# An attention loop on TensorE: two steps of scores, then two steps of weighted sums

## The edit

The loop over steps goes by two: the scores of steps k + 2 and k + 3 are made, then the weighted sums of steps k and k + 1. The buffers stay as they are.

```diff
+    TOGETHER_STEPS = 2
...
-                for k in range(STEPS):
-                    if k + 1 < STEPS:
-                        if (k + 1) % (QH * KT) == 0:
-                            begin_group(r, (k + 1) // (QH * KT))
-                        scores(r, k + 1)
+                for k in range(0, STEPS, TOGETHER_STEPS):
+                    ahead = k + TOGETHER_STEPS
+                    if ahead < STEPS:
+                        if ahead % (QH * KT) == 0:
+                            begin_group(r, ahead // (QH * KT))
+                        for i in range(TOGETHER_STEPS):
+                            scores(r, ahead + i)
                     elif not last:
                         begin_group(r + 1, 0)
-                        scores(r + 1, 0)
-                    weighted_v(r, k)
+                        for i in range(TOGETHER_STEPS):
+                            scores(r + 1, i)
+                    for i in range(TOGETHER_STEPS):
+                        weighted_v(r, k + i)
 
             begin_group(0, 0)
-            scores(0, 0)
+            for i in range(TOGETHER_STEPS):
+                scores(0, i)
```

## The program it belongs to

```python
q = heads(jnp.einsum('bsh,oh->bso', x, q_weight) * q_dc[:, None, :])
k = heads(jnp.einsum('bsh,oh->bso', x, k_weight) * k_dc[:, None, :])
v = heads(v_flat)
attn = jnp.einsum('bhqd,bhkd->bhqk', q, k) * scale   # B = 2, 16 heads, S = 1024
attn = jax.nn.softmax(attn, axis=-1)
out = jnp.einsum('bhqk,bhkd->bhqd', attn, v)
```

## Baseline

| | before |
|---|---|
| time, median of 3 | 414.32 us |
| span of the profiled execution | 410.5 us |
| TensorE matmuls, busy | 371.9 us (91%) |
| ScalarE, busy | 296.6 us (72%) |
| VectorE, busy | 195.5 us (48%) |
| GpSimd, busy | 82.7 us (20%) |
| time of the profiled execution itself | not listed apart; the three runs are 415.15, 413.95 and 414.32 us |

### Profiler output for the unedited kernel

One profiled execution on the slowest core, in us unless ns is written; L12 is line 12 of the kernel. 1 busy time (PEld: TensorE's weight loads), 2 busy tenths in 40 slices (PEclk: granted clock), 3 DMA queues, 4 the chain that ended last, 5 costly groups with the idle time before them and its releaser, 6 DMA issues.

```text
span 410.5 us, 6148 instructions
## 1 busy us (share of the span) xinstructions
PE 371.9 (91%) x2083; PEld 148.0 (36%) x2083; DVE 195.5 (48%) x295; ACT 296.6 (72%) x359; POOL 82.7 (20%) x65
## 2 busy tenths in 40 slices
PE   0989879867999999999999999999999999998744
PEld 0845764553222222222222222222222222687633
DVE  2979797970042241340340440430431422799993
ACT  1433835525999999999999999999999999102220
POOL 6733494500710000000000000000000000045660
PEclk9999889978999999999999999999999999999987
DMA  7500599526000280370280290190090000000122
GB/s 211 187 1 2 178 135 271 184 96 234 31 10 6 61 115 9 66 103 11 55 111 13 45 121 13 29 138 13 16 149 17 13 1 14 10 6 0 51 78 77
DMA packets 18295, 29.55 MB, mean 72 GB/s; under 512 B 4448, under 2 KB 6368, under 8 KB 17888
## 3 DMA queue, kind: packets, MB, share of 16 engines
q1 hardware_dynamic: 18272, 29.25, 34.2%
HBM read 18.76 MB, written 8.39 MB: 66 GB/s over the span
## 4 chain that ended last, share of the span: by engine, by line
issue 53%; DVE 34%; PE 7%; POOL 2%; DMA 2%; ACT 1%; DVEq 1%; SPq 0%; ACTq 0%; POOLq 0%
DVE fin L853 13%; DVE fin L851 3%; PE ps L951 2%; DMA probs<-in_x_dram 2%; DVE probs L686 2%; DVE stacks L892 1%; POOL diag L441 1%; DVE small L761 1%; DVE attn_T L729 1%; PE ps L987 1%; DVE small L889 1%; DVE stacks L750 1%; DVE parts L730 1%; DVE small L763 1%; DVE stacks L752 1%
## 5 line engine op out<-in xcount | busy, mean ns | idle before, releaser
L616 ACT ACTIVATE probs<-ps 128x1024 f32<-128x1024 f32 (+1 forms) x264 | 248.4, 995 | 5.2 <-PE ps L1091 1.5
L1107 PE MATMUL ps<-probs,v_cur 128*32 128x512 f32 x1024 | 136.4, 605 | 0.9 <-ACT probs L616 0.9
L1091 PE MATMUL ps<-stacks 98*128 98x512 bf16 x512 | 133.7, 382 | 1.8 <-ACT w_skip L509 1.5
L1091 PEld LDWEIGHTS ps<-stacks 98*128 98x128 bf16 x512 | 39.6, 98 | 140.9 <-ACT probs L616 109.8
L851 DVE LOAD_MASK_SELECT fin<-ps x16 | 0.2, 14 | 184.5 <-issue 184.5
L853 DVE RECIPROCAL fin<-fin 128x512 f32<-128x512 f32 x16 | 53.6, 3353 | 0.5
L448 POOL COPY v_cur<-v_sb 128x512 f32 (+1 forms) x8 | 5.3, 669 | 171.3 <-PE ps L1107 171.3
L1107 PEld LDWEIGHTS ps<-probs,v_cur 128*32 128x32 f32 x1024 | 20.2, 108 | 54.2 <-ACT probs L616 50.7
L627 ACT ACTIVATE stacks<-ps 128x512 bf16<-128x512 bf16 x8 | 4.8, 597 | 42.5 <-PE ps L1162 42.5
L951 PE MATMUL ps<-xn_T,wqk_T 128*128 128x512 f32 x64 | 30.3, 624 | 0.0
L471 POOL TENSOR_TENSOR stacks<-stacks 128x512 f32<-128x512 f32 x7 | 9.2, 1320 | 85.1 <-DVE stacks L755 83.0
(11 more groups left out here) (120 smaller groups left out, 314.1 us busy)
## 6 DMA issues: line engine op xcount, KB each, us to landing
stacks<-parts_dram SPq DMA_DIRECT2D x96, 128.0 KB, 5.8
parts_dram<-parts SPq DMA_DIRECT2D x4, 1536.0 KB, 5.9
x_res<-in_x_dram SPq DMA_DIRECT2D x2, 1024.0 KB, 6.5
attn_T<-fin SPq DMA_DIRECT2D x64, 32.0 KB, 1.9
out_dram<-probs SPq DMA_DIRECT2D x8, 256.0 KB, 2.5
probs<-in_x_dram SPq DMA_DIRECT2D x2, 512.0 KB, 6.3
probs<-in_x_dram SPq DMA_DIRECT2D x1, 1024.0 KB, 7.5
styles<-in_cond_dram SPq DMA_DIRECT2D x2, 128.0 KB, 4.8
```

The source lines that it names most:

```text
L616: nc.scalar.activation(probs[:, at:at + n * BANK], ps[:, bank:bank + n, :].rearrange("p a n -> p (a n)"), ACT.Exp, scale=SCALE).then_inc(e ...
L1091: ins = nc.tensor.matmul(ps[:, 2 * (i % S_BUFS) + h, :], k_stack[0:STACK + 2, a, j + h, kt * P:(kt + 1) * P], q_stack[0:STACK + 2, a, j + ...
L1107: ins = nc.tensor.matmul(ps[j * HEAD_W:(j + 1) * HEAD_W, 2 * S_BUFS + qh, :], v_cur[:, a, kt, j, :], probs[:, at:at + BANK], start=(kt == ...
```

## Measured

Run time went up by 4.8%.

The kernel takes 435.38 us (median of 4 runs, 430.38 to 435.82) against 414.13 us before (4 runs, 413.84 to 415.15): a ratio of 1.0475, 95% interval 1.0419 to 1.0531. It is slower by 21 us. The profiled execution took 435.03 us, with a span of 433.3 us against 410.5 us.

A forecast was written before the change was run, and what follows sets the result against it. The prediction took TensorE to bound the loop at 1.97 us a step. Two steps were to take 4.25 us against 3.93 us, and 64 x 0.32 = 20.5 us more gave 435 us, range 427 to 443 us.

The forecast's parts named there:

- TensorE sets the pace of the loop before: Loop of 128 steps, about 97 to 350 us: TensorE, not ScalarE, was claimed to set the 1.97 us a step.
- What ScalarE has to spare: Loop before: ScalarE was claimed to need 1.85 us of each 1.97 us step, leaving 0.1 us.
- The 0.93 us between exponentials: Start of the loop before: spacing of ScalarE's six exponentials, (5.65 - 1.02) / 5, giving 1.85 us a step.
- Two changeovers between scores and weighted sums fewer in two steps: TensorE's loop: one changeover of each kind fewer in two steps, 0.09 and about 0.08 us, claimed to save 0.17 us.
- 4 x 0.46 + 0.08 = 1.92 us: Paired weighted sums on TensorE: four groups at 0.46 us each plus 0.08 us for the changeover back to scores.
- The fourth piece waits until 1.80 us after the first: Score row, three buffers: fourth piece waits for the first's exponential; three pieces fill 1.32 us, TensorE stands still 0.48 us.
- Two steps take 4.25 us, 64 times: Loop after: 1.80 + 0.44 + 0.09 + 4 x 0.46 + 0.08 = 4.25 us against 3.93 us, 64 x 0.32 = 20.5 us more.
- all 64 are alike: Loop after: each of the 64 double steps was counted with four score pieces and the same 0.32 us more.
- ScalarE's four exponentials hide inside: Double step after: ScalarE's four exponentials were to take 3.7 us and hide inside the 4.25 us.
- the other stages do not change: Stages before and after the loop were claimed to stay the same, adding nothing to the time.
- The other side: Loop: first exponential ready when the fourth piece is reached, only changeovers count, 11 us less, 403 us; chance of faster 0.05.

## Afterwards

### Why the prediction was right

The main cause of the measured outcome, a loop of 275.1 us in place of 253.9 us (21.2 us more), is that the change makes four pieces of scores stand in a row with three score buffers, so that TensorE waits for the exponential of the first piece. With the fourth piece moved between the two weighted sums, the scores still running two steps ahead, the kernel took 413.99 us, as before; with the exponentials cut to a quarter and the new order kept, it took 395.38 us. Its loop then took 235.7 us, so the waits are worth 39.3 us. Against that stand 15.6 us that the cheaper changeovers give back (the loops of the two orders, both with short exponentials, took 251.3 and 235.7 us) and 2.6 us of waits that the kernel before has too (253.9 against 251.3 us): 39.3 - 15.6 - 2.6 = 21.1 us, the measured 21.2 us but for rounding.

1. *TensorE sets the pace of the loop before, 1.97 us a step.* Right. With the exponentials cut to a quarter (0.38 in place of 1.02 us) and the order of before, a step still took 1.96 us and the kernel 410.01 us. What ScalarE has to spare was read a little too small. The 0.93 us between exponentials was averaged over six exponentials, one of which already waits for TensorE; the first two begin 0.92 us apart (98.30 and 99.22), as do the four of a double step after ((3.77 - 1.02) / 3), so that a step needs 1.84 us of ScalarE. Nothing in the forecast hangs on it.

2. *Two changeovers between scores and weighted sums fewer in two steps save 0.17 us.* Right in kind, too small. Without waits two steps of the new order took 3.68 us against 3.93 us, 0.25 us less; with short exponentials the two orders stood 14.6 us apart as whole kernels. The part that was missed lies within the paired weighted sums. Each of the two has two groups of matmuls (four records each), and 0.46 us had been taken from group to group, the one such distance that the trace before has. After the change the four groups begin at 204.10, 204.55, 204.98 and 205.41 and the scores at 205.95, so that only the first distance is 0.45 us and the next two are 0.43 us: 1.85 us where 4 x 0.46 + 0.08 = 1.92 us had been reckoned. The Trainium skill, TensorEngine Tiling (Array Packing), Key Properties, says that a change of tiling mode drains TensorE. By that rule a changeover here costs, as scores use all 128 columns of the array and a weighted sum 32. The traces fit it with a gap of 0.31 us in place of 0.22 us into the weighted sums, but the type changes there too, from bf16 to float32, and no run separated the two, so that which of them costs is not shown.

3. *The fourth piece waits until 1.80 us after the first, and TensorE stands still for 0.48 us.* Right to 0.01 us: 201.76 to 203.56. The beginning of the loop before had shown the distance (97.57 to 99.38 us), since there too the fourth piece follows three with no weighted sum between. The Trainium skill, ScalarE: Activation LUTs, What ACT_TABLE_LOAD costs, puts an instruction with immediate scale and bias at 186 ns + 0.833 ns an element, by which an exponential of 1,024 elements takes an estimated 1.04 us; the trace has 1.02 us.

4. *Two steps take 4.25 us, 64 times, thus 20.5 us more.* The sum is right to 1 us of the loop's 21.2 us, but by two errors against each other, and that is luck. The ordinary double step takes 4.19 us, so that it costs 0.26 us, not 0.32, and 55 of them give 14.3 us, not 17.6. The step of the prediction that failed is that all 64 are alike. In 8 of them a step of three pieces makes five in a row, two of them wait, and the double step takes 4.89 us against 4.03 us before: 6.9 us, not 2.6. The last of the 64 has no scores ahead of it and costs nothing.

5. *ScalarE's four exponentials hide inside, and the other stages do not change.* Right for ScalarE: its four take 3.77 us of 4.19 us, and it then waits for scores. The stage ahead of the loop ended 2.0 us later in the profiled execution after (99.58 against 97.57 us) with no change in its code; the granted clock of TensorE in 20 to 30 us was 0.57 against 1.00 in that one. In four further kernels with the change's or the old order, and nothing altered in that stage but a fill by GpSimd in two, it ended at 96.54 to 99.53 us. So that stage alone differs by up to 3 us between executions, and no run ties the 2.0 us to the change.

6. *The other side, 403 us if the first exponential were ready in time.* The condition was met with short exponentials, and the time was 395.38 us: the mechanism holds, the prize was sized 8 us too small. The changeovers were worth 15.6 us in the loop and not 11, and 2.6 us came from waits that the kernel before has at its start, at its end and in its steps of three pieces.

### What to carry to other kernels

Before a row of work is made longer to save changeovers, count the buffers it runs through: a row of n + 1 pieces with n buffers puts the whole way of one piece through the other engine (here 1.80 us) into the row, and only the n pieces (1.32 us) hide it. The place where the loop fills for the first time can show that way in the trace of before, as it did here. The Trainium skill, Perfetto Trace Analysis, Optimization Strategy, says that the same gap repeating on the engine that should be saturated can mean that there is not enough SBUF or PSUM for the next tile, by the number of buffers or their size; the trace agrees, with 0.48 us in each double step of four pieces. Count the irregular steps apart: 8 of 64 double steps made a third of the loss. Whether smaller pieces in more buffers, within the same six banks, would let the longer row pay with whole exponentials, no run here shows.

### What the runs showed of the hardware

In a longer row the groups of weighted-sum matmuls on 32 columns follow each other more closely after the first: they begin at these times (each line from a window of its own, after the change; the first group is at 204.10).

```profile
204.55 1.04 PE L1109 MATMUL ps<-probs,v_cur 128*32 128x512 f32 x8
204.98 1.04 PE L1109 MATMUL ps<-probs,v_cur 128*32 128x512 f32 x8
205.41 0.61 PE L1109 MATMUL ps<-probs,v_cur 128*32 128x512 f32 x4
```

The distances are 0.45, 0.43 and 0.43 us. Before, where there are only two groups in a row, the one distance was 0.46 us (202.80 to 203.26).

An exponential of 128 x 256 elements from PSUM took 385 ns and one of 128 x 1024 1,021 ns in the kernel before (means of 248 each); the row with the short ones, this shape alone:

```profile
L621 ACT ACTIVATE probs<-ps 128x256 f32<-128x256 f32 x248 | 91.6, 385 | 139.2 <-PE ps L1096 131.0
```

The stage ahead of the loop, the same in all kernels here but for a fill by GpSimd in two of them, ended between 96.54 and 99.58 us, and the stretches with a lowered granted clock fell differently in it (0.57 to 1.00 in 20 to 30 us). Comparing the loop alone, from its first scores to the next stage, is therefore the surer measure than comparing spans.
